# A two-layer attention kernel: weights and low parts placed elsewhere at the loop's ends, and x's channel sums taken by TensorE in the prologue

## The edit

In the prologue x's sums move from GpSimd (pair sums) and VectorE (two reductions) to TensorE, which multiplies all of x by the averaging mask into one bank; VectorE reduces that bank. The square root of the group norm, the Tanh table's load and step 0's cast to float16 take earlier places in ScalarE's list, and the last two of x's eight transposes (6 and 7) move into period 0, in another bank. GpSimd clears the second layer's weights before its share of the norm, which now also waits for VectorE's norm of step 0. ScalarE's part of the weights goes to period 0's end. In period 1 the four low parts go from VectorE to GpSimd, ahead of its scaling for step 2, and step 2's cast on ScalarE goes from behind the gates to ahead of the exponentials. In period 8 VectorE's weights and biases of the second layer go behind the gating and the copies of PT; GpSimd's square of x goes behind the low parts.

```diff
@@ -263,6 +262,9 @@
 
 
 
+        GN_SH = 6
+        XT_EARLY = 6
+        bank_x = lambda i: PS[2 + i % 2] if i < XT_EARLY else PS[5]
         WPREP2 = 16 + 12 + 1 + 5 + 3
         LZ0, LF, LZ, LV = 7, 2, 5, 4
         LOOPS = (NS - 4) // 2
@@ -452,20 +454,23 @@
 
         def pool_period(pool, j, par, tail=True, stats=True):
             LN = j + 1 < NS
-            own = tail and not (j == 1)
             if LN:
                 pool_ln_rstd(pool, j + 1, 1 - par)
             if tail:
                 pool_norm(pool, j - 1, (0, 1))
                 pool_norm(pool, j - 1, (2, 3))
+            if j == 1:
+                p_low(pool, nc.gpsimd, j - 1, range(4))
             if LN:
                 pool_ln_scale(pool, j + 1, 1 - par)
-            if own:
+            if tail and j > 1:
                 p_low(pool, nc.gpsimd, j - 1, (0, 1))
-            if stats:
+            if stats and j < NS:
                 pool_sqx(pool, j - 3)
-            if own:
+            if tail and j > 1:
                 p_low(pool, nc.gpsimd, j - 1, (2, 3))
+            if stats and j >= NS:
+                pool_sqx(pool, j - 3)
             if LN:
                 pool_ln_low(pool, j + 1, 1 - par)
             if j + 3 < NS:
@@ -526,18 +531,14 @@
                                         pattern=[[0, A2], [-1, D]], channel_multiplier=1).then_inc(zeros_z, 1)
             nc.gpsimd.tensor_copy(ident16[:, :], ident[:, :]).then_inc(zeros_z, 1)
 
-            chunk = lambda e: x_tok[:, e].rearrange("p b d -> p (b d)")
-            for k in range(2):
-                for e in (2 * k, 2 * k + 1):
-                    pool.wait_ge(x_in[e], 16)
-                nc.gpsimd.tensor_tensor(gn_x[k], chunk(2 * k), chunk(2 * k + 1), ALU.add).then_inc(x_sum, 1)
             nc.gpsimd.memset(zbd[:, :, :, :].rearrange("p e k c -> p (e k c)").bitcast(f32), 0.0).then_inc(zeros_z, 1)
             for k in range(2):
                 nc.gpsimd.memset(Z[:, k].rearrange("p f k e d b -> p (f k e d b)").bitcast(f32), 0.0).then_inc(zeros_z, 1)
-            pool.wait_ge(gn_ok, 9)
+            pool_clear2()
+            pool.wait_ge(gn_ok, GN_SH)
             pool.wait_ge(wts_in, WTS)
+            pool.wait_ge(ln_0, 6)
             pool_ln_front(pool, 1, 1)
-            pool_clear2()
             pool_ln_front(pool, 2, 0)
             for j in range(3):
                 pool_period(pool, j, j % 2, tail=j >= 1, stats=False)
@@ -595,6 +596,10 @@
             dst = znT[:, :, :].rearrange("p k c -> p (k c)").rearrange("p (k f n) -> p k f n", f=A4, n=N)
             nc.scalar.copy(dst, src).then_inc(zT_ok, 1)
 
+        def act_xT(act, i):
+            act.wait_ge(xT_mm, i + 1)
+            nc.scalar.copy(xT[:, COLS * i:COLS * i + COLS], bank_x(i)[:, :]).then_inc(xT_ok, 1)
+
         def act_weights(act):
 
             for r in range(2):
@@ -656,9 +661,8 @@
                     t_high(range(5))
                     act_ln_square(act, 2, 0)
                     t_high(range(5, H))
+                    act_xT(act, 6)
                     act_ln_high(act, 1, 1, 0)
-                    nc.scalar.activation(scrap[:, 0:1], minus_half[:, 0:1], ACT.Tanh)
-                    act_weights(act)
                 else:
                     t_high((0, 1, 2))
                     p_high((0, 1))
@@ -667,6 +671,7 @@
                     act_ln_square(act, 3, 1)
                     t_high((5, 6, 7))
                     PT_copy(1)
+                    act_ln_high(act, 2, 0, 1)
                 exps((0,))
                 gates((0, 1))
                 exps((1,))
@@ -674,10 +679,11 @@
                     PT_copy(3)
                 gates((2, 3))
                 if j == 0:
+                    act_xT(act, 7)
                     act_znT(act, 1)
-                else:
-                    act_ln_high(act, 2, 0, 1)
                 exps((2, 3))
+                if j == 0:
+                    act_weights(act)
                 return
             if A:
                 t_high((0, 1, 2))
@@ -714,19 +720,18 @@
                 nc.scalar.activation(gn_sq[:, e], x_tok[:, e].rearrange("p b d -> p (b d)"), ACT.Square).then_inc(sq_ok, 1)
             for e in range(A2):
                 nc.scalar.copy(x_perm[:, :, e], x_tok[:, e]).then_inc(xp_ok, 1)
-            def xT_copy(i):
-                act.wait_ge(xT_mm, i + 1)
-                nc.scalar.copy(xT[:, COLS * i:COLS * i + COLS], PS[2 + i % 2][:, :]).then_inc(xT_ok, 1)
-            xT_copy(0)
-            act.wait_ge(gn_ok, 8)
+            act.wait_ge(gn_ok, GN_SH - 1)
             nc.scalar.activation(gn_r[:, :], gn_tmp[:, 2], ACT.Sqrt).then_inc(rsq, 1)
-            xT_copy(1)
-            xT_copy(2)
+            act_xT(act, 0)
+            act_xT(act, 1)
+            act_xT(act, 2)
             act_ln_square(act, 0, 0)
-            xT_copy(3)
+            act_xT(act, 3)
             act.wait_ge(ln_v0, 1)
             nc.scalar.activation(ln_rs[:, 0], ln_inv[:, :], ACT.Sqrt).then_inc(ln_0, 1)
-            xT_copy(4)
+            nc.scalar.activation(scrap[:, 0:1], minus_half[:, 0:1], ACT.Tanh)
+            act_xT(act, 4)
+            act_ln_high(act, 0, 0, 0)
 
             act.wait_ge(wT_mm, 2)
             for g in range(A2):
@@ -735,11 +740,8 @@
                               0.25).then_inc(wprep_a, 1)
             act.wait_ge(wts_in, WTS)
             nc.scalar.mul(bg_h[:, :], bg_in[:, :], 0.5).then_inc(wprep_a, 1)
-            act_ln_high(act, 0, 0, 0)
-            xT_copy(5)
+            act_xT(act, 5)
             act_znT(act, 0)
-            xT_copy(6)
-            xT_copy(7)
             act_ln_square(act, 1, 1)
             nc.scalar.copy(Wg_s[:, HI], wg_in[:, :, :].rearrange("p h c -> p (h c)")).then_inc(wprep_a, 1)
             for j in range(3):
@@ -924,10 +926,6 @@
                 dve_ln_centre(dve, j + 2, par)
             if stats:
                 dve_stats(dve, s - 1)
-            if j == NS:
-                dve_weights2(dve)
-            if j == NS + 1:
-                dve_biases2(dve)
 
             for h in range(H if A else 0):
                 if h == 3 and B:
@@ -939,8 +937,6 @@
                     dve_gate_weights(dve)
                 if j == 0 and h == 2:
                     dve_ln_centre(dve, 2, 0)
-                if j == 1 and h in (2, 4):
-                    p_low(dve, nc.vector, 0, (h - 2, h - 1))
             if B and not A:
                 gate_o(range(A2))
             if tail:
@@ -960,10 +956,13 @@
                     dve_stats_sq(dve, s - 1)
                 if k == 2 and tail:
                     PT_copy(2)
+            if tail and not A:
+                PT_copy(2)
             if stats and not A:
                 dve_stats_sq(dve, s - 1)
-            if tail and not A:
-                PT_copy(2)
+            if j == NS:
+                dve_weights2(dve)
+                dve_biases2(dve)
 
         WP1 = 3 + 4 + 1 + 1
 
@@ -1019,38 +1018,31 @@
                 return nc.vector.tensor_reduce(out, v.rearrange("p (b d) -> p d b", d=D), op=ALU.add, axis=AX.X)
             for e in range(A2):
                 dve.wait_ge(sq_ok, e + 1)
-                gn_reduce(gn_part[:, 1, :, e], gn_sq[:, e]).then_inc(sqred, 1)
-                if e == 1:
-                    dve.wait_ge(x_sum, 1)
-                    gn_reduce(gn_part[:, 0, :, 0], gn_x[0]).then_inc(gn_ok, 1)
+                gn_reduce(gn_part[:, :, e], gn_sq[:, e]).then_inc(sqred, 1)
             dve.wait_ge(sqred, 4)
-            nc.vector.tensor_reduce(gn_sum[:, 1], gn_part[:, 1], op=ALU.add, axis=AX.X).then_inc(gn_ok, 1)
-            dve.wait_ge(x_sum, 2)
-            gn_reduce(gn_part[:, 0, :, 1], gn_x[1]).then_inc(gn_ok, 1)
+            nc.vector.tensor_reduce(gn_sum[:, :], gn_part[:, :, :], op=ALU.add, axis=AX.X).then_inc(gn_ok, 1)
+            dve.wait_ge(x_sum, 1)
+            gn_reduce(gn_mean[:, :], PS[1][:, :]).then_inc(gn_ok, 1)
+            dve.wait_ge(gn_ok, 2)
+            nc.vector.tensor_tensor(gn_tmp[:, 0], gn_mean[:, :], gn_mean[:, :], ALU.mult).then_inc(gn_ok, 1)
+            dve.wait_ge(gn_mm, 1)
             dve.wait_ge(gn_ok, 3)
-            nc.vector.tensor_tensor(gn_sum[:, 0], gn_part[:, 0, :, 0], gn_part[:, 0, :, 1], ALU.add).then_inc(gn_ok, 1)
+            nc.vector.scalar_tensor_tensor(out=gn_tmp[:, 1], in0=PS[0][:, 0:D], scalar=EPS, in1=gn_tmp[:, 0],
+                                           op0=ALU.add, op1=ALU.subtract).then_inc(gn_ok, 1)
+            dve.wait_ge(gn_ok, 4)
+            nc.vector.reciprocal(gn_tmp[:, 2], gn_tmp[:, 1]).then_inc(gn_ok, 1)
 
             dve.wait_ge(wT_mm, 1)
             nc.vector.tensor_copy(wqT[:, :, :], bcast(PS[4][:, 0:D], 1, A2)).then_inc(wprep, 1)
             nc.vector.tensor_copy(wkT[:, :], PS[4][:, D:2 * D]).then_inc(wprep, 1)
-            dve.wait_ge(gn_mm, 1)
-            nc.vector.tensor_copy(gn_mv[:, :, :].rearrange("p k d -> p (k d)"), PS[0][:, 0:2 * D]).then_inc(gn_ok, 1)
-            dve.wait_ge(gn_ok, 5)
```

(56 more changed lines are left out.)

## The computation

```
x = x + L0(gn(x))        # gn: mean and variance of each image and channel over 32 x 32 positions
x = x + L1(gn(x))
# L0: layer norm over 32 channels; q, k, v and a gate (8 heads of 16); at every position attention
#     among the 16 images; times sigmoid(gate); times Wo, plus bo
# L1: sparse norm; a, b = sigmoid(Wg z + bg) * (Wl z + bl); k_ijc = sum_t a_itc b_jtc;
#     sparse norm of k; sigmoid(W_go z + b_go) * (W_lo k + b_lo)
# x: (16, 32, 32, 32) float32
```

## Where the time went without the edit

| | |
|---|---|
| median of 3 runs | 329.82 us (329.68 to 332.94) |
| profiled execution | 330.46 us, span 328.4 us |
| busy: PE, DVE, ACT, POOL | 245.6, 256.8, 214.8, 196.9 us |
| chain that ended last | DVE 43%, PE 35%, ACT 7%, issue 5%, POOL 5% |
| granted TensorE clock, mean | 0.907 |
| clock 0 to 22 us; 25 to 36; 40 to 54 | 1.00; 0.50; 1.00 |
| clock 60 to 67 us; 234 to 240; 240 to 249 | 0.58; 0.50; 1.00 |

### Its profile

The page is one execution under the profiler, slowest core; times in us unless marked ns, Lnnn a source line. Parts: engine busy times, 40 slices in busy tenths (PEclk is TensorE's granted clock), DMA queues, the critical chain, the costliest instruction groups (busy, mean ns, idle before and its releaser), DMA issues.

```text
span 328.4 us, 8118 instructions
## 1 busy us (share of the span) xinstructions
PE 245.6 (75%) x3326; PEld 148.7 (45%) x3326; DVE 256.8 (78%) x451; ACT 214.8 (65%) x393; POOL 196.9 (60%) x172
## 2 busy tenths in 40 slices
PE   0055956688779889889899899792386398999983
PEld 0045523166266366356356455560351134555663
DVE  4985798997779899899897896899767665442683
ACT  4734679469759878788789688693171255775390
POOL 6891686806988988988958827329056367000052
PEclk9995699599969999999999999997589579999996
DMA  7200204002203112113032032200000003655115
GB/s 244 49 0 0 65 26 106 2 2 64 66 2 98 32 43 67 26 54 73 6 83 49 2 85 69 45 2 1 0 2 2 1 0 70 165 155 146 52 57 199
DMA packets 32576, 18.14 MB, mean 55 GB/s; under 512 B 21084, under 2 KB 29596, under 8 KB 32540
## 3 DMA queue, kind: packets, MB, share of 16 engines
q1 hardware_dynamic: 32540, 17.63, 19.9%
HBM read 8.18 MB, written 5.77 MB: 42 GB/s over the span
## 4 chain that ended last, share of the span: by engine, by line
DVE 43%; PE 35%; ACT 7%; issue 5%; POOL 5%; DMA 2%; SPq 1%; DVEq 0%; ACTq 0%
PE PS L1189 30%; DVE t_sb L936 5%; DVE nmax L953 5%; DVE S_sb L957 4%; DVE og L907 4%; DVE gn_part L1019 3%; DVE sums L868 3%; DVE Z L1179 2%; PE PS L1258 2%; DVE PP L912 2%; DVE xT L897 1%; PE PS L1206 1%; DVE W_p L977 1%; DMA x_tok<-in_x 1%; ACT t_sb L628 1%
## 5 line engine op out<-in xcount | busy, mean ns | idle before, releaser
L1189 PE MATMUL PS<-znT,A_bd 128*128 128x512 f16 x192 | 49.5, 404 | 14.9 <-DVE t_sb L936 13.5
L438 POOL TENSOR_TENSOR S_sb<-S_sb,rden 128x512 f32<-128x512 f32 x32 | 35.0, 1117 | 25.7 <-DVE rden L887 25.7
L936 DVE TENSOR_TENSOR t_sb<-PS,t_sb 128x512 f16<-128x512 f32 x64 | 41.0, 685 | 10.0 <-ACT t_sb L628 9.9
L628 ACT CAST t_sb<-PS 128x512 f16<-128x512 f32 x64 | 36.4, 608 | 17.2 <-PE PS L1189 16.1
L1189 PEld LDWEIGHTS PS<-znT,A_bd 128*128 128x128 f16 x192 | 17.5, 102 | 45.4 <-DVE t_sb L936 27.1
L444 POOL TENSOR_TENSOR PP<-S_sb,PP 128x512 f16<-128x512 f32 x28 | 32.0, 1157 | 5.6 <-ACT PP L622 5.6
L1189 PEld LDWEIGHTS PS<-PP,Z 128*128 128x128 f16 x512 | 29.2, 114 | 12.9 <-issue 12.3
L614 ACT COPY u_sb<-PS 128x512 f32<-128x512 f32 x64 | 32.7, 616 | 1.8 <-PE PS L1189 1.8
L1189 PE MATMUL PS<-zbd,t_sb 128*128 128x64 f16 x768 | 27.7, 196 | 6.8 <-DVE t_sb L936 4.5
L1189 PEld LDWEIGHTS PS<-zbd,t_sb 128*128 128x128 f16 x768 | 25.0, 100 | 15.1 <-DVE S_sb L957 6.6
L1189 PE MATMUL PS<-PP,Z 128*128 128x128 f16 x512 | 31.3, 219 | 0.5 <-DVE S_sb L957 0.4
(11 more groups left out here) (206 smaller groups left out, 541.6 us busy)
## 6 DMA issues: line engine op xcount, KB each, us to landing
Z<-zn_dram SPq DMA_DIRECT2D x64, 64.0 KB, 2.9
x_tok<-in_x SPq DMA_DIRECT2D x4, 512.0 KB, 5.8
zn_dram<-zn_tok SPq DMA_DIRECT2D x8, 256.0 KB, 2.0
zbd<-znT SPq DMA_DIRECT2D x32, 64.0 KB, 2.0
out_x<-u_sb SPq DMA_DIRECT2D x4, 512.0 KB, 3.2
k_dram<-og SPq DMA_DIRECT2D x3, 512.0 KB, 4.8
th<-k_dram SPq DMA_DIRECT2D x12, 128.0 KB, 2.8
PP<-u_sb SPq DMA_DIRECT2D x8, 128.0 KB, 2.6
```

The costliest lines, as they stand in the source:

```text
L438: nc.gpsimd.tensor_tensor(P, P, bcast(rden[:, 32 * k:32 * k + 32], 2, N), ALU.mult).then_inc(p_nrm, 1)
L628: nc.scalar.copy(t_sb[:, HI, :, h], bank_tg(h)[:, :].rearrange("p (q i) -> p q i", i=N)).then_inc(t_hi, 1)
L936: nc.vector.tensor_tensor(t_sb[:, LO, :, h], bank_tg(h)[:, :].rearrange("p (q i) -> p q i", i=N), t_sb[:, HI, :, h], ALU.subtract).then_in ...
L1189: return nc.tensor.matmul(o, l, r, start=start, stop=stop)
```

## Expected

Bounds: VectorE's weights ahead of the gating, the prologue's chain, TensorE's t in step 1, GpSimd in step 2. Gains of 7.5, 5.5, 0.3 and 1.7 us sum to 15: 329.8 to 315 us, range 310.5 to 320.

## Measured

New time over old: 0.9411, so faster.

The changed kernel takes 310.54 us (median of 4 runs, 308.69 to 310.63), the kernel before on the same chip 329.75 us (329.53 to 332.94). The ratio is 0.9411, 95% interval 0.9374 to 0.9448: 19.2 us faster, 4 us more than the sum of 15 us that was forecast. The profiled execution took 310.55 us, its span is 308.5 us. A run more than 1.5% above the fastest of its kernel counts as slow: the ratios and rows leave it out, the medians and ranges hold it.

A forecast was written before the change was run, and what follows sets the result against it.

The forecast's parts named there:

- the sum of 15 us: Whole kernel: the forecast's total gain, 329.8 minus 15 giving 315 us.
- periods 1 and 2: Loop steps 1 and 2: gain 0.3 us from low parts leaving VectorE, about 1.7 us from step 2's earlier cast.
- The loop's end: Period 8: with weights and biases behind the gating, gating starts about 8 us sooner; gain 7.5 us.
- the moved work takes 6 us: Loop's end: weights and biases, 15.5 us before, take an estimated 6 us, fitting the 9 us VectorE mostly waits.
- The prologue: Prologue and step 0: gains of 4.4 and 3 us, less 1 us for centring and 1 us for transposes; net 5.5.
- The group norm's shift: Prologue: two VectorE reductions, a sum and a copy leave the chain, one 0.7 us PSUM reduction is added; gain 4.4 us.
- x's sums by TensorE: Prologue: eight float32 products at 0.92 us, full clock, end near 12.5 us, before VectorE's squares do.
- From the end of A's products to the first t: Prologue: 7.3 us shrinks to about 4.3 with the cast ahead of A's eviction and two transposes moved out; gain 3.
- Step 1's centring: Prologue into step 1: the centring, later on GpSimd, gives back 1 us.
- the transposes put inside step 0: Step 0: x's last two transposes, moved inside it, give back another 1 us.
- t's own path: Step 2: the cast comes 4 us earlier, but t's path leaves only about 1.7 us of that as gain.
- The low parts' move: Step 1: four low parts leave VectorE, but TensorE runs t without a gap at the lower clock; gain 0.3 us.

## Review

### Why the prediction was right in direction and too small

**The main cause.** Three moves, each on the chain in its own stretch, make the 19.2 us. By starts of the same instruction in the two traces, 7.7 us came off by the end of step 0, 5.2 in periods 1 and 2, and 8.3 at the loop's end: 21.2 in all, of which the second layer, with the same instructions, gave 1.3 back. Each move taken back alone cost 6.9, 3.2 and 7.6 us of whole time, 17.7 of 19.4 us by the ratios. Against the forecast the largest miss is in periods 1 and 2, 5.2 us where 2.0 were forecast.

**The loop's end: right.** The forecast was 7.5 us, since the gating of period 8 waited behind the second layer's weights on VectorE while TensorE idled 10.27 us. It measured 8.3 in the two traces, and with the weights, the biases and GpSimd's square of x put back the kernel took 317.31 us, 7.6 more, the gating starting right where the weights ended. The estimate that the moved work takes 6 us where GpSimd is idle, and that this fits into VectorE's waiting, also held: it took 5.6 us, and the next gating still waited 1.33 us for TensorE behind it.

**The prologue: the sums nearly as forecast, the rest right only in its total, 2.2 us too small.** Forecast 5.5 us net, measured 7.7 at the first sum of step 0; with all of the prologue and period 0 put back the kernel took 316.69 us, 6.9 more. The terms came out otherwise than forecast:

- The group norm's shift came 4.1 us earlier (forecast 4.4). x's sums by TensorE ended at 14.1 us (forecast 12.5, at the full clock): the first ran at the lower level, 1.19 us a record against 0.59 from 9.2 us on. It cost next to nothing, as VectorE's squares ended at 13.9 us.
- From the end of A's products to the first t a gain of 3 us was forecast, by casting step 0 ahead of A's eviction and moving two of x's transposes out; 1.3 came (7.3 to 6.05 us). That cast waited for VectorE's norm until 23.7 us, and A's eviction behind it began 2.5 us after A's products had ended.
- What made up for it was not forecast: 1.3 us ahead of A's products, mostly since the masking product took 1.22 us with GpSimd idle instead of 2.29 beside it, and 1.7 us in A's products, at a granted clock of 1.00 instead of 0.50.
- Step 1's centring gave back 1.4 us (forecast 1): ScalarE's first eviction of t stood behind its square for step 1, which waited 2.10 us for VectorE's part of that centring. So up to the first low part of t 6.9 us were gained where 6.4 were forecast, in part by luck.
- That the transposes put inside step 0 give back 1 us is wrong: step 0 gained 0.8 more. The transposes did cost, 0.5 us between the first and the last score maximum; but ahead of the first maximum 1.3 us were gained, 1.0 of them since one 128x16 scaling on VectorE took 0.17 us instead of 1.16, no longer running beside GpSimd.

**Periods 1 and 2: the step that failed.** The forecast gave 2.0 us, 0.3 in period 1 and 1.7 in period 2: it saw that GpSimd had waited 11.35 us for step 2's cast, let the cast come 4 us earlier, and let "t's own path" keep all but 1.7 us of that. The cast came 5.2 us earlier beyond what step 0 had gained, and all of it arrived: the last subtraction of period 2 moved 5.2 us beyond step 0, 4.9 of them in period 2. With only the cast put late again the first score maximum of period 2 came 4.0 us later and the kernel took 313.65 us, 3.6 more by the ratios. In the trace of before TensorE ended t at 90.5 us and then waited 1.77 us for GpSimd's low parts, about the room that the forecast counted (TensorE before, then after):

```profile
88.76 1.76 PE L1189 MATMUL PS<-znT,A_bd 128*128 128x512 f16 x6 [2.22 <-DVE t_sb L936]
92.29 2.06 PE L1258 MATMUL PS<-ident,PP 128*128 128x128 f16 x16 [1.77 <-POOL PP L444]
...
81.79 1.57 PE L1181 MATMUL PS<-zbd,t_sb 128*128 128x64 f16 x48 [0.36 <-DVE t_sb L934]
```

But that end of t was not wholly t's own. The trace of before shows ScalarE idle ahead of each of three casts of P, which wait for GpSimd's normalizing, and t's remaining evictions behind them in the same list:

```profile
84.32 0.62 ACT L622 CAST PP<-S_sb 128x512 f16<-128x512 f32 x1 [0.88 <-POOL S_sb L438]
85.34 0.62 ACT L622 CAST PP<-S_sb 128x512 f16<-128x512 f32 x1 [0.40 <-POOL S_sb L438]
86.36 0.62 ACT L622 CAST PP<-S_sb 128x512 f16<-128x512 f32 x1 [0.40 <-POOL S_sb L438]
...
87.41 1.54 ACT L628 CAST t_sb<-PS 128x512 f16<-128x512 f32 x3
```

The bound that was taken for t's was in large part GpSimd's, passed on through ScalarE's order. With the cast late but ScalarE evicting all of t ahead of the casts of P, t's last low part ended 1.7 us earlier (82.24 against 83.89 us), and yet the first score maximum did not move forward (87.48 against 87.03), because TensorE's transposes of P wait for GpSimd's low parts too. Two ways led through the same engine, and the forecast capped one by the other. After the change t does come last, but by little: the scores wait 0.36 us for it, at 81.79 us instead of 94.14. Beyond what step 0 had gained, TensorE's end of t itself moved 2.4 us (90.52 to 80.39), the 1.77 us of waiting went, and the clock gave 0.6; that is nearly all of the 4.9 us by which the first score maximum moved.

**The clock adds to it.** In the trace of before the granted clock is 0.50 between 90 and 95 us, after TensorE's waits in period 2 (us; busy time of PE, PEld, DVE, ACT, POOL; granted clock; DMA share, GB/s):

```profile
90.00:95.00 5.00, 3.22 (x34) 2.47 (x33) 3.01 (x5) 1.92 (x4) 5.00 (x5) 0.50 0.00 0
```

The transposes of P took 2.06 us and the 48 score products behind them 2.70, after the change 1.21 and 1.57. Part of this overlaps with VectorE; from the transposes' start to the first maximum it is 0.6 us (3.37 to 2.81). When TensorE waited longer still, 3.21 us with the cast late and all of t evicted first, the clock was 0.50 from 84 to 90 us, and by period 8 that execution lay 3.0 us behind the one with the cast late alone; their whole times, by the ratios 1.0 us apart, don't separate them.

**The low parts' move: worth little, as forecast (0.3 us).** With the four low parts alone back on VectorE the ratio was 0.9412 against 0.9411, with an interval of about 1 us to either side; in the rows the loop ran 0.9 us later, 0.2 of it there before period 1.

**What stays open.** The second layer gave 1.3 us back in the profile of after (70.2 against 68.9 us) and varied from 67.9 to 71.5 with the same instructions in the other kernels; which of its waits varies was not followed up. How the prologue's 7.7 us divide between x's sums, the reordering, GpSimd's later norm and the clock is read from the two traces; they were not undone one by one. At the loop's end the weights, the biases and GpSimd's square of x were put back together; only the weights are tied to the gating's start by a row.

### What to carry to other kernels

When a wait goes away, don't cap the gain by the next path's present end before asking what that path waits for: in an in-order list it may be the same engine, through an instruction that stands ahead. Work that nothing needs soon, but that stands ahead of an instruction on the chain, costs its length, less what the engine would have waited anyway (here 10.2 us of weights held the gating back by 7.8); put it behind and check that it fits the wait there. A small operation's duration is not a property of it alone: look at what the neighbouring engine runs beside it before carrying it to another place. Hold a clock reading against the durations of one instruction at either level.

### What the runs showed of the hardware

- VectorE's small casts and scalings can take several times longer beside GpSimd. With the loop's end as before, a 32x32 cast took 1.03 us while GpSimd normalized, and a 128x64 scaling by a constant took 4.00 us, ending at 232.56, 0.06 us behind GpSimd's clearing (228.98 + 3.52 = 232.50). After the move, with GpSimd idle, they took 0.16 and 0.20 us. The 128x1024 masking product in the prologue fell from 2.29 to 1.22 us when GpSimd's share of the norm was made to wait. The Trainium skill, SBUF — State Buffer, section Who interferes with whom, says that copies, casts and tensor_scalar on VectorE can take a port pair which it shares with GpSimd for a whole instruction, while the other blocks, and that a VectorE instruction with two inputs in SBUF contends with one of GpSimd that reads SBUF; the traces agree in these numbers.
- At the start of an execution the profile's granted clock of 1.00 was not the level that TensorE ran at. In the kernel before, 128x128 float32 transposes took 421 ns each until 21.4 us, as long as later at a granted clock of 0.50 (429 ns), and 286 from 22 us; in the changed kernel the first records of x's sums took 1.06 to 1.19 us and those from 8.8 us on 0.59.
- A's products took 3.63 us at a granted clock of 0.50 and 1.97 at 1.00. In the changed kernel TensorE had been busy with x's sums from 5.4 to 14.1 us, and stayed at the higher level until 22.3 us; in the kernel before TensorE had done almost nothing until 17.8 us, reached the higher level near 21.4 and fell from it near 25.0 us. In both the products of A came after TensorE had waited for VectorE, 3.1 us before and 1.7 us after the change; that the earlier start, and not the sums, kept them at the higher level was not tested.
